# Routing of the expert layer: logits from the raw rows beside their statistics, the softmax over tokens in halves, its denominators moved to the up products

## The edit

The mixer stage now ends with copies of the raw sums to SBUF (`raw`), two at a time, and TensorE turns these at once. The row statistics are read from `raw`. The logits are products of the turned raw rows with `phin`, whose mean over the features is now taken out, so that the mean of a row drops out; the row's norm multiplies the logits behind the product. The second layout comes from transposes of the first. The softmax over tokens goes in halves of 4 images, unnormalised; its denominators become `factor`, a column for each group of experts, which multiplies where the up products are copied out of PSUM. The normalised rows `xn` are made by GpSimd. The softmax over experts, its turn and the normalised residual (`h` in PSUM, by ScalarE in place) move behind the laying out of `xs`, the last two into the expert stage. `xs` is cleared in three parts.

```diff
-                    nc.vector.scalar_tensor_tensor(mem.phin[:, half], mem.phi.rearrange("p (a n) -> p a n", a=2)[:, half],
-                                                   mem.phi_scale, mem.phi_n2, ALU.mult, ALU.mult)
+                    centred = nc.vector.scalar_tensor_tensor(mem.phin[:, half], bank(mem, 5, EXPERTS, DH), -1.0 / D,
+                                                             mem.phi.rearrange("p (a n) -> p a n", a=2)[:, half], ALU.mult, ALU.add)
+                chain.settle(ve, centred)
+                for half in range(2):
+                    nc.vector.scalar_tensor_tensor(mem.phin[:, half], mem.phin[:, half], mem.phi_scale, mem.phi_n2, ALU.mult, ALU.mult)
                 ve.wait_ge(a_exp, 1)
                 nc.vector.tensor_scalar(mem.a_neg, mem.a_neg, -1.0, None, ALU.mult)
...
+                for half in range(2):
+                    last = nc.tensor.matmul(bank(mem, 5, EXPERTS, DH), mem.ones[0:DH, 0:DH],
+                                            mem.phi[:, half * EXPERTS:(half + 1) * EXPERTS], start=half == 0, stop=half == 1)
                 last.then_inc(phi_sums, 1)
                 for k in range(CH, 2 * CH):
...
+                for a in range(2):
+                    pe.wait_ge(turn_kept, 2 + a)
+                    turn_raw(nc, mem, a).then_inc(turn_made, 1)
...
+                for a in range(2):
+                    act.wait_ge(out_made, a + 1)
+                    nc.scalar.activation(mem.raw[:, 2 * a:2 * a + 2, :], bank(mem, a, 2 * D, BLK).rearrange("p (i d) -> p i d", i=2),
+                                         ACT.Copy).then_inc(turn_kept, 1)
+                act.wait_ge(turn_made, 3)
+                nc.scalar.activation(mem.rawT[0], raw_turned(mem, 0), ACT.Copy)
...
                 nc.vector.tensor_tensor(tile, tile, chunk(flow(UNITS - 1), 1), ALU.add).then_inc(last_z_made, 1)
                 gate_chunk(2)
-                row_stats(nc, mem, ve, out_psum, out_made, 1)
+                row_stats(nc, mem, ve, lambda i: mem.raw[:, i, :], turn_kept, 2)
...
+def turn_raw(nc, mem, a):
+    for half in range(2):
+        for i in (2 * a, 2 * a + 1):
+            last = nc.tensor.transpose(bank(mem, TURN_RAW_BANK + a, BLK, DH, (2 * half + i - 2 * a) * BLK), mem.raw[:, i, half * DH:(half + 1) * DH],
+                                       mem.ident[0:BLK, 0:BLK])
+    return last
+def raw_turned(mem, a):
+    return bank(mem, TURN_RAW_BANK + a, T, DH).rearrange("p (h t) -> p h t", h=2)
 def sums(mem, i):
...
+        lT_psum = [bank(mem, k, 2 * BLK, EXPERTS) for k in (4, 6)]
+        lc_psum = [bank(mem, k, 2 * EXPERTS, BLK).rearrange("p (i n) -> p i n", i=2) for k in (5, 7)]
+        d_psum = [bank(mem, k, 2 * EXPERTS, BLK) for k in (5, 7)]
...
-                pool.wait_ge(d_turned, 1)
-                nc.gpsimd.memset(mem.xs, 0.0).then_inc(xs_zeroed, 1)
+                step.settle(pool, nc.gpsimd.memset(mem.factor, 0.0))
+                pool.wait_ge(norm_made, 1)
+                for i in range(NBLK):
+                    nc.gpsimd.tensor_scalar(mem.xn[:, i, :], mem.raw[:, i, :], mem.moments[:, i, 0:1], mem.norm[:, i:i + 1],
+                                            ALU.subtract, ALU.mult).then_inc(xn_made, 1)
+                    pool.wait_ge(xn_made, i + 1)
+                pool.wait_ge(lT_made, 2)
+                for part in (slice(0, 2 * T), slice(3 * T + NBLK * EXPERTS, XS_COLS)):
+                    nc.gpsimd.memset(mem.xs_flat[:, part], 0.0).then_inc(xs_zeroed, 1)
+                pool.wait_ge(xs_zeroed, 2)
+                pool.wait_ge(tok_summed, 1)
+                pool.wait_ge(slot_shift, 1)
+                pool.wait_ge(d_turned, 2)
+                nc.gpsimd.memset(mem.xs_flat[:, 2 * T:3 * T + NBLK * EXPERTS], 0.0).then_inc(xs_zeroed, 1)
             @block.vector
             def _(ve):
...
                 chain.settle(ve, nc.vector.scalar_tensor_tensor(mem.norm, mem.rstd, 1e-12, mem.norm, ALU.mult, ALU.max))
-                chain.settle(ve, nc.vector.reciprocal(mem.norm, mem.norm))
...
-                for i in range(2):
-                    nc.vector.tensor_scalar(mem.xn[:, i, :], sums(mem, i), mem.moments[:, i, 0:1], mem.norm[:, i:i + 1],
-                                            ALU.subtract, ALU.mult).then_inc(xn_ready, 1)
...
+                nc.vector.reciprocal(mem.norm, mem.norm).then_inc(norm_made, 1)
+                ve.wait_ge(norm_made, 1)
+                for a in range(2):
+                    blocks = slice(2 * a, 2 * a + 2)
+                    ve.wait_ge(lc_made, a + 1)
+                    nc.vector.tensor_tensor(mem.lc[:, blocks], lc_psum[a],
+                                            mem.norm[:, blocks].unsqueeze(2).broadcast_to([BLK, 2, EXPERTS]), ALU.mult).then_inc(lc_scaled, 1)
+                def over_tokens(a):
+                    return mem.tok_stat[:, 4 * a:4 * a + 4].unsqueeze(2).broadcast_to([EXPERTS, 4, M])
+                for a in range(2):
+                    lT = lT_psum[a].rearrange("p (b t) -> p b t", t=M)
+                    eT = mem.eT[:, 2 * a * BLK:2 * (a + 1) * BLK].rearrange("p (b t) -> p b t", t=M)
+                    ve.wait_ge(lT_made, a + 1)
+                    chain.settle(ve, nc.vector.tensor_reduce(mem.tok_stat[:, 4 * a:4 * a + 4], lT, AX.X, ALU.max))
+                    nc.vector.tensor_tensor(eT, lT, over_tokens(a), ALU.subtract).then_inc(tok_shift, 1)
                 over_slots = mem.slot_stat.unsqueeze(2).broadcast_to([BLK, NBLK, EXPERTS])
-                ve.wait_ge(l_made, 1)
...
-                ve.wait_ge(lc_made, 1)
-                peaks = chain.add(nc.vector.tensor_reduce(mem.slot_stat, lc_psum, AX.X, ALU.max))
-                ve.wait_ge(tok_exp, 1)
...
+                ve.wait_ge(mask_made, 3)
+                ve.wait_ge(xn_made, NBLK)
                 ve.wait_ge(d_turned, 1)
-                ve.wait_ge(mask_made, 7)
...
                     step.then_inc(d_masked, 1)
-                ve.wait_ge(slot_exp, 1)
-                chain.settle(ve, nc.vector.tensor_reduce(mem.slot_stat, lc_psum, AX.X, ALU.add))
-                chain.settle(ve, nc.vector.reciprocal(mem.slot_stat, mem.slot_stat))
-                nc.vector.tensor_tensor(mem.c_soft, lc_psum, over_slots, ALU.mult).then_inc(c_ready, 1)
+                ve.wait_ge(tok_exp, 2)
+                ve.wait_ge(tok_shift, 2)
+                peaks = chain.add(nc.vector.tensor_reduce(mem.slot_stat, mem.lc, AX.X, ALU.max))
+                sums_at = chain.add(nc.vector.tensor_reduce(mem.tok_stat, mem.eT.rearrange("p (b t) -> p b t", t=M), AX.X, ALU.add))
+                ve.wait_ge(chain.sem, peaks)
+                nc.vector.tensor_tensor(mem.c_soft, mem.lc, over_slots, ALU.subtract).then_inc(slot_shift, 1)
+                ve.wait_ge(chain.sem, sums_at)
+                nc.vector.reciprocal(mem.tok_stat, mem.tok_stat).then_inc(tok_summed, 1)
+                cells = mem.ident[0:EXPERTS, 0:EXPERTS]
+                nc.vector.tensor_reduce(mem.of_four, cells.rearrange("p (g r) -> p g r", r=4), AX.X, ALU.add)
+                chain.settle(ve, nc.vector.tensor_reduce(mem.in_four, cells.rearrange("p (g r) -> p r g", r=4), AX.X, ALU.add))
+                ve.wait_ge(tok_summed, 1)
+                ve.wait_ge(mask_made, 8)
+                nc.vector.tensor_tensor(mem.weights, mem.in_four.unsqueeze(2).broadcast_to([EXPERTS, 4, IMAGES]),
+                                        mem.tok_stat.unsqueeze(1).broadcast_to([EXPERTS, 4, IMAGES]), ALU.mult).then_inc(weighed, 1)
                 ve.wait_ge(xs_made, 1)
-                ve.wait_ge(xs_zeroed, 1)
+                ve.wait_ge(xs_zeroed, 3)
                 lay_wide(nc, mem, slice(0, 2)).then_inc(begun.wide_laid, 1)
                 lay_wide(nc, mem, slice(2, PAIRS)).then_inc(begun.wide_laid, 1)
+                ve.wait_ge(slot_exp, 1)
+                chain.settle(ve, nc.vector.tensor_reduce(mem.slot_stat, mem.c_soft, AX.X, ALU.add))
+                chain.settle(ve, nc.vector.reciprocal(mem.slot_stat, mem.slot_stat))
+                nc.vector.tensor_tensor(mem.c_soft, mem.c_soft, over_slots, ALU.mult)
+                chain.settle(ve, nc.vector.reciprocal(mem.rstd, mem.rstd))
+                nc.vector.scalar_tensor_tensor(mem.shift, mem.moments[:, :, 0], -1.0, mem.rstd, ALU.mult, ALU.mult)
...
+                nc.scalar.activation(mem.rawT[1], raw_turned(mem, 1), ACT.Copy).then_inc(rawT_kept, 1)
                 act.wait_ge(var_ready, 1)
...
-                act.wait_ge(shift_made, 1)
-                for i in range(2, NBLK):
-                    nc.scalar.activation(mem.xn[:, i, :], sums(mem, i), ACT.Identity, bias=mem.shift[:, 0, i:i + 1],
-                                         scale=mem.norm[:, i:i + 1]).then_inc(xn_late, 1)
...
-                act.wait_ge(xn_turned, 1)
-                nc.scalar.activation(mem.xnT[:, 0, :], turn_psum[0], ACT.Copy).then_inc(xn_kept, 1)
...
-                nc.scalar.activation(mem.eT, mem.eT, ACT.Exp).then_inc(tok_exp, 1)
...
```

(149 more changed lines are left out.)

21 lines of the change are left out of this document (2 added, 19 removed).

## What the kernel has to compute

```python
h = _layernorm(h + attn(h))            # input of the expert layer
h = _layernorm(h + ffn(h))             # output
...
def ffn(x, phi, scale, w1, b1, w2, b2):
    xn = _l2norm(x, axis=2)
    phin = scale * _l2norm(phi, axis=0)
    logits = jnp.einsum('bmd,dnp->bmnp', xn, phin)
    d = softmax(logits, axis=1)                          # over the tokens
    c = softmax(logits.reshape(b, m, n * p), axis=-1)    # over the experts
    xs = jnp.einsum('bmd,bmnp->bnpd', xn, d)
    h = gelu(jnp.einsum('bnpd,ndh->bnph', xs, w1) + b1)
    ys = jnp.einsum('bnph,nhd->bnpd', h, w2) + b2
    return jnp.einsum('bnpd,bmnp->bmd', ys, c)
```

## Baseline

| | |
|---|---|
| median of 3 runs | 360.26 us (359.4 to 361.33) |
| the profiled execution's own time | 358.35 us |
| its span, slowest core (3) | 356.5 us |
| spans of the 8 cores | 350.9 to 356.5 us |
| busy share TensorE / VectorE / ScalarE / GpSimd | 84% / 56% / 35% / 24% |
| DMA, mean over the span | 250 GB/s, 89.13 MB |

### Profiler output for the unedited kernel

The page is one execution under the profiler, slowest core; times in us unless marked ns, Lnnn a source line. Parts: engine busy times, 40 slices in busy tenths (PEclk is TensorE's granted clock), DMA queues, the critical chain, the costliest instruction groups (busy, mean ns, idle before and its releaser), DMA issues. The chain is left out here.

```text
span 356.5 us, 6301 instructions; the slowest of 8 cores (350.9 to 356.5 us)
## 1 busy us (share of the span) xinstructions
PE 300.0 (84%) x2544; PEld 185.5 (52%) x2544; DVE 199.6 (56%) x319; ACT 126.5 (35%) x292; POOL 86.7 (24%) x70
## 2 busy tenths in 40 slices
PE   0899999947787988999789999999999948769983
PEld 1774478623433546888566345444444424646562
DVE  4999966999999999999855211111211201010113
ACT  1111154789999779687234000010000000000013
POOL 1000123025789986766511000000000000000000
PEclk9999999965999999999998999999999989998998
DMA  7999601999997261533690599999999999999970
GB/s 189 331 329 219 146 2 24 356 317 345 332 352 266 71 247 50 158 109 99 208 353 23 175 307 321 340 340 345 338 342 335 347 349 340 311 309 343 347 262 26
DMA packets 13221, 89.13 MB, mean 250 GB/s; under 512 B 1724, under 2 KB 2492, under 8 KB 4808
## 3 DMA queue, kind: packets, MB, share of 16 engines
q1 hardware_dynamic: 13036, 88.62, 76.1%
q10 hardware_dynamic: 156, 0.11, 0.1%
HBM read 88.49 MB, written 0.24 MB: 249 GB/s over the span
## 5 line engine op out<-in xcount | busy, mean ns | idle before, releaser
L1235 DVE TENSOR_TENSOR_SCAN late_slots<-late_slots,psum 128x864 f32<-128x864 f32 x32 | 62.3, 1951 | 1.4 <-PE psum L740 0.3
L1684 ACT ACTIVATE mix_flat<-psum 128x192 f32<-128x192 f32 x16 | 5.3, 331 | 139.2 <-PE psum L1624 139.2
L1728 DVE TENSOR_TENSOR mix_flat<-psum,owner 128x288 f32<-128x288 f32 x16 | 7.3, 457 | 77.1 <-PE psum L1632 77.1
L979 ACT ACTIVATE late_slots<-late_slots,behind_slots 128x280 f32<-128x280 f32 x96 | 43.6, 521 | 13.0 <-DVE late_slots L1235 9.4
L1098 POOL TENSOR_TENSOR late_slots<-late_slots 128x864 f32<-128x864 f32 x17 | 34.3, 2018 | 14.3 <-DVE late_slots L1235 12.9
L749 PE MATMUL psum<-late_slots,ident 128*128 128x432 f32 x68 | 30.4, 571 | 4.3 <-POOL late_slots L1098 4.2
L1328 PE MATMUL psum<-early_slots,xs_flat 128*16 128x384 f32 x252 | 32.7, 506 | 0.0
L1624 PE MATMUL psum<-early_slots,rows 128*32 128x192 f32 x504 | 27.5, 344 | 5.7 <-DMA early_slots<-in_experts 5.7
L1710 DVE COPY rows<-psum 128x384 f32<-128x384 f32 x16 | 8.9, 558 | 41.3 <-PE psum L1328 36.9
L1102 POOL TENSOR_TENSOR late_slots<-late_slots 128x864 f32<-128x864 f32 x14 | 28.2, 2022 | 12.2 <-DVE late_slots L1235 12.2
L1214 DVE TENSOR_TENSOR psum<-late_slots,psum 128x864 f32<-128x864 f32 x28 | 29.7, 1061 | 2.2 <-PE psum L694 0.7
(11 more groups left out here) (240 smaller groups left out, 451.0 us busy)
## 6 DMA issues: line engine op xcount, KB each, us to landing
early_slots<-in_experts SPq DMA_DIRECT2D x42, 1152.0 KB, 29.3
late_slots<-in_experts SPq DMA_DIRECT2D x11, 1152.0 KB, 24.8
middle_slot<-in_experts SPq DMA_DIRECT2D x6, 1152.0 KB, 28.8
early_slots<-in_x_rest SPq DMA_DIRECT2D x3, 1512.0 KB, 18.8
w_slot<-in_experts SPq DMA_DIRECT2D x2, 1152.0 KB, 36.4
late_slots<-c_kept SPq DMA_DIRECT2D x5, 432.0 KB, 4.2
late_slots<-in_experts SPq DMA_DIRECT2D x2, 768.0 KB, 37.3
early_slots<-in_x_rest SPq DMA_DIRECT2D x2, 756.0 KB, 18.7
```

Source lines behind the costliest of these rows:

```text
L979: last = nc.scalar.activation(images(chunk(mem.decay[u % DECAYS], k))[:, :, live], images(chunk(mem.dt[d], c))[:, :, live], ACT.Exp, scale ...
L1235: nc.vector.tensor_tensor_scan(tile[:, order], mem.decay[u % DECAYS][:, order], in_psum(u)[:, order], 0.0, ALU.mult, ALU.add).then_inc(sca ...
```

## On the chip

Slower: a run takes 0.58% more time than it did.

| | before | after |
|---|---|---|
| median of 20 runs each | 360.57 us (359.26 to 363.0) | 362.52 us (360.96 to 377.21) |
| ratio after / before | | 1.0058, 95% interval 1.0043 to 1.0074 |
| spans of the 8 cores in the profiled execution | 350.9 to 356.5 us | 356.2 to 359.6 us |
| mean granted clock, by core | 0.959 to 0.977 | 0.940 to 0.955 |

A forecast was written before the change was run, and what follows sets the result against it. The prediction took the expert stage as bound by its weight loads, the first waiting on the routing. Masks 3.0 us earlier, with the 4.3 us behind them unchanged, summed to -3.0 us: 357.2 us, 8 in 10 between 354.8 and 360.2.

The forecast's parts named there:

- the routing sets the end, almost one for one: Routing before the expert stage: time saved there reaches the kernel's end almost one for one, until 6.6 us are saved.
- work of about 5 us leaves the way to the masks and 1.2 us comes, 3.8 us net: Routing, last statistics to masks, 9.5 us: about 5 us goes, about 1.2 us is added; masks expected 3.0 us earlier.
- GpSimd takes 0.5 us a block of 72x192: Routing: GpSimd makes four normalised blocks of 192 columns at about 0.5 us each; the VectorE masks wait for all four.
- the 4.3 us from the masks to the up products stay, and the up products after them: End of routing: 4.3 us from masks to up products stay, one turn replaced by other work; up products start near 191.4 us.
- The way to the other side: Routing: 16 idle transposes fewer lower TensorE's clock and GpSimd's blocks take twice the estimate, leaving 361 us; slower given 0.09.
- the work moved into the expert stage costs nothing: Group 0 of the experts: the rest of the change fits while four loads are in flight; no time added.

## Looking back

### Why the prediction was wrong

The forecast was 357.2 us, 3 us faster; the kernel took 362.52 us, against 360.57 before. The main cause has two parts, each worth about 3 us. The rewritten routing has GpSimd normalise the rows, which takes 1.00 us a block where 0.5 was assumed. And TensorE's clock, which was assumed to stay as it was, fell to 0.50 on all cores in the second half of the routing; the 16 idle transposes that the change took out at the head of the routing had kept it up in the old kernel, to the first up products on four cores and nearly so far on the others. With the rows normalised on VectorE alone the ratio to the kernel before went from 1.0058 to 0.9978, with 23 more idle transposes alone to 0.9970, and with both (13 idle ones sufficed) to 0.9912; this last kernel is called the repaired one below. Each ratio is to the kernel before on the same chip. Three points on the way are used below: the masks (VectorE multiplies the softmax weights by a mask), the up products of the first group of experts, and the first new load of weights, which waits for these.

- **That the routing sets the end, almost one for one: right.** The DMA engines are idle until the first up products free a slot, and then move weights without a break. Over the eight cores the first new load was issued at 199.8 us after the change instead of 197.5, and the median rose by 2.0 us. The repaired kernel issued it 3.8 us earlier and took 3.2 us less; the old kernel without its 16 idle transposes issued it 7.3 us later and took 6.4 us more. The three other kernels lie within 0.8 us of this rule. What remained behind the first load went with the chip and its rate of loading, not with the kernel: 156.2 to 156.7 us in four profiled executions at 335 to 339 GB/s, three of them of new kernels, and 158.0 to 158.4 us in three at 329 to 331 GB/s, two of them of old ones.
- **That work of about 5 us leaves the way to the masks and 1.2 us comes, 3.8 us net: about right.** On the slowest core of the kernel after, the softmax was ready to be masked 5.55 us behind the start of the statistics, where the old kernel needed 9.54 us. The copies of the raw rows let the statistics start 0.5 us later against the last product of the mixer, so 3.5 us net were saved. In the repaired kernel, where VectorE makes the normalised rows in 1.24 us, the masks came 3.0 us earlier, which is the forecast 3.0, though that was forecast with GpSimd as the limit: this agreement is luck.
- **That GpSimd takes 0.5 us a block of 72x192: wrong, the first step that failed.** It was scaled from a product of two tensors, 2018 ns for 864 columns. The operation here subtracts and multiplies by a value of each row, and takes 1.00 us for 192 columns; the four blocks took 4.31 us, where about 2 had been put in. The masks, which write over the raw rows and must wait for all four blocks, started 0.6 us earlier than before on the mean (189.9 us) instead of 3.0 us. VectorE stood idle for 3.1 us until then. The same operation on VectorE takes 0.36 us. The Trainium skill, GPSIMD Engine Reference, section on engine selection, names VectorE for elementwise work, and the trace agrees with that choice. It also calls one-input operations on GpSimd roughly line-rate; the measured 1.00 against 0.36 us for this form decides otherwise.
- **That the 4.3 us from the masks to the up products stay, and the up products after them: wrong, the second step that failed.** Masks to up products became 6.2 us (4.2 before, mean over the cores), and up products to the first load 3.7 us (2.7 before), at a granted clock of 0.50, the 1.2 GHz level, on all cores from 190 to 195 us and through much of the up products. In the repaired kernel, which does the same work there at a clock of 1.00, they are 4.0 and 2.2 us. The sum of the means closes: masks 0.6 us earlier, then 2.0 and 1.0 us longer, makes 2.4 us later for the first load.
- **The way to the other side was named, and given 0.09.** It had both failed steps in it: the clock lower over the routing and GpSimd's blocks at twice the estimate. This is what came; the price put on it, 361 us, was 1.5 us short.
- **What the clock's fall hangs on.** Not on the wait for GpSimd: on the slowest core it fell within 186 to 187 us, before the long wait of TensorE (on two cores only later), and with the rows on VectorE it fell too (0.50 from 188 us on). What went ahead on that core were 5 us in which TensorE was busy 0.5 to 0.9 of each. The old kernel without its 16 idle transposes lost the clock as well, and became 1.9% slower with nothing of the change in it. The Trainium skill, TensorE: Matmul & The Clock Gate, section on the HAM clock gate, says that the low clock is the default and that activity releases it. By that rule work that computes nothing can be worth its place, and these runs agree: 13 idle transposes more, beside the rows on VectorE, brought 0.50 to 1.00. But the busy share of the profile does not tell which activity does it: the clock also fell, and stayed low, under a TensorE that was busy all the time, as the last part shows.
- **That the work moved into the expert stage costs nothing: not contradicted.** The copies with the factor take 0.62 us instead of 0.56, and TensorE's group needs 8.04 us instead of 7.98, but the loads set the pace. The repaired kernel has all of it and is 0.9% faster than the kernel before.
- **What stays open.** The two parts are not simply added: 0.80% and 0.88% would make 1.68%, and together they gave 1.46%; the difference is within the intervals. The change took out 25 idle transposes in the routing and put in 7, and no run put the 16 at its head back into the new kernel, so what they alone would do there is not shown. And the idle transposes that hold the clock on all cores were found for the repaired kernel only; with 10 more (six at the end of the mixer stage, four around the turn of the softmax) in the old one it still fell on two cores, and the 0.15% gained there is within the uncertainty. How much of the 0.9% would remain against an old kernel with a full clock was not measured. An estimate from its trace: from the masks to the first load it took 6.1 us on the four cores that kept the clock and 6.9 us on the mean of all eight (up to 7.8 us), so a full clock would bring the first load about 0.8 us earlier (up to 1.6 us on single cores), of the 3.8 us that the repaired kernel gained.

### What to carry to other kernels

Count idle fillers as part of the path: before taking them out, ask what the rows behind them would take at the low clock (here 1.14 us instead of 0.69 for each block of the products that make the expert inputs), and look at the granted clock first when a shorter path runs longer. Price a move to another engine by the same form of operation on that engine, not by columns of another form. When work leaves a path whose end starts a long stream of loads, judge the result by the issue of the first load; here what came behind it was the same to 0.5 us among the executions with the same rate of loading, whatever the kernel, and about 2 us longer where the rate was lower.

### What the hardware showed that was not expected

- GpSimd: the subtract and multiply by row values took 1003 ns for 72x192, 2.8 times VectorE's 364 ns from the same source. Its product of two tensors took 2018 ns for 128x864, so by columns this form is more than twice as dear (5.2 against 2.3 ns a column).
- Once low, the clock stayed low under full work: in the old kernel without the 16 idle transposes TensorE was idle for 2 us, and then ran at 0.50 from 186.0 to 200.8 us, though it was busy for all of that time, with small products and transposes.
- The clock also fell under full work. In the kernel before, on core 3, TensorE was busy for 7.7 of the 7.8 us from 186.0 to 193.8 us, at 1.00, and then the clock fell:

```profile
186.00:190.00 4.00, 4.00 (x35) 3.04 (x33) 3.11 (x9) 1.90 (x3) 0.00 (x0) 1.00 0.41 143
193.00:194.00 1.00, 1.00 (x12) 0.81 (x12) 0.49 (x3) 0.45 (x3) 0.00 (x0) 0.87 0.00 0
194.00:195.00 1.00, 1.00 (x5) 0.20 (x5) 0.40 (x2) 0.96 (x3) 0.00 (x0) 0.50 0.00 0
```

- The clock differs by core in one execution of one kernel: of the kernel before, cores 0, 1, 2 and 5 kept 1.00 to the end of the first up products (2.78 us) and cores 3, 4, 6 and 7 did not (3.6 to 4.1 us).
